# Experts chosen for eight token tiles in one pass instead of two halves, with redundant products in TensorE's wait

## The chip, the core and the metric

The kernel runs on one core of one Trainium2 chip, on all of the core's engines: TensorE (PE) for matrix products, VectorE (DVE) and ScalarE (ACT) for elementwise work, GpSimd (POOL) for a few elementwise steps and for indirect DMAs, SyncE (SP) for plain DMAs. The metric is the device time of one execution in microseconds; a lower time is better.

## What is computed

One block of a perceiver: 1024 rows (16 steps of 64) of 512 numbers go through a cross attention over a context, a linear attention with rotary features, and a feed-forward part. The feed-forward part is a causal self-attention with its projection, a layer norm, and a mixture of 16 experts of which each row takes two. The change lies between that projection and the experts:

```python
hidden_after_attn = hidden_states + proj_out
ln2 = _layernorm(hidden_after_attn, ln2_weight, ln2_bias).reshape(-1, H_)
T = ln2.shape[0]
logits = ln2 @ router_weight.T
probs = jax.nn.softmax(logits, axis=-1)
top_p, top_i = jax.lax.top_k(probs, TOP_K)
cap = int(np.ceil(T * TOP_K / E * CAP_FACTOR))
exp_idx = top_i.reshape(-1)
onehot = jax.nn.one_hot(exp_idx, E, dtype=jnp.int32)
pos = (jnp.cumsum(onehot, axis=0) * onehot).sum(-1) - 1
keep = pos < cap
buf = buf.at[exp_idx, pos_c].add(ln2[tok] * keep[:, None].astype(dtype))
h1 = jax.nn.gelu(jnp.einsum('ech,efh->ecf', buf, moe_w1))
h2 = jnp.einsum('ecf,ehf->ech', h1, moe_w2)
out_ent = h2[exp_idx, pos_c] * (gate * keep.astype(dtype))[:, None]
moe_out = jnp.zeros((T, H_), dtype).at[tok].add(out_ent)
return hidden_after_attn + moe_out.reshape(S_, B_, H_)
```

A row's place in its expert's buffer of 160 slots is the count of earlier rows that chose the same expert. So the places of a tile depend on the choices of all tiles before it.

## The kernel before

The program is written engine by engine. Each engine runs its own list in order, and semaphores tie the lists together. Rows are worked in NT = 8 tiles of 128; HT = 4 tiles are a half. The stages ahead of the change (cross attention, linear attention, self-attention) end at about 343 us, and the expert loop runs from about 398 us to the end. Between them lies the stretch that the change touches.

In it, for each tile r, TensorE makes the projection (line 774), VectorE adds the residual (line 1556) and normalises (lines 1185 to 1195, with GpSimd's power of -1/2 at line 1094 in the middle), TensorE transposes the tile (line 410), ScalarE applies weight and bias (line 871, four instructions) and TensorE multiplies by the router's weights (line 753, 16 columns). TensorE's steps are staggered by hand: in step n it makes the projection of tile n, the transposes of tile n-1 and the router product of tile n-2.

The choice of the experts is made in two halves of four tiles. `shifted(h)` waits for the half's four router products and subtracts each row's largest logit (lines 1506 and 1507); ScalarE takes the exponential (line 1051); `chosen_experts(h)` makes the probabilities, the two largest of each row with their indices (lines 1518 and 1521), the one-hot table and `both`, the sum of a row's two one-hots (line 1526). TensorE's `cumulate(h)` counts with a triangular and an all-ones matrix how many earlier rows chose each expert (lines 742 and 745). `positions(h)` (lines 1537 to 1550) makes from it the slots (`scat`, line 1544) and then, tile by tile, `onehot0`, the one-hot of the slots of expert 0.

Two things use the positions. TensorE's `hot(r)` (line 760) gathers expert 0's rows by products with `onehot0`, accumulated over the eight tiles in banks 0 to 3, so that the first expert needs no trip through memory. GpSimd scatters every row with its token number, gates and expert to the DRAM buffer `dispatched`, two indirect DMAs a tile (line 1155), sixteen in all. SP waits for all sixteen (line 372) and then loads the rows of expert 1 (lines 377 and 378), the metadata of all experts (lines 383 and 385), and later rows and weights (lines 377 to 398).

The order of the halves is written out: on VectorE `shifted(0)` stands behind the norm of tile 5 and `chosen_experts(0)` behind that of tile 6; `positions(0)` and the whole second half stand behind the norm of tile 7. On TensorE `cumulate(0)` stands ahead of the transposes of tile 7, and behind the last router product come `hot(0), hot(1), hot(2), cumulate(1), hot(3)` and then, through lines 848 and 849, `hot(4)` to `hot(7)`. Behind them stand the first expert's products (line 811 for layer 1, lines 820 to 833 for layer 2), with the transposes of expert 1's rows (`buf_t`, lines 410 and 795) in the middle of its layer 2. VectorE turns the metadata into gates and tokens in `slot_tables` (lines 1575 to 1582), behind the inputs of expert 1 and ahead of the outputs of expert 0.

Of the kernel before, what the change touches and what calls it, by code (L numbers as in the profile page):

```python
# [16 lines left out]
ALU = mybir.AluOpType  # L17
ACT = mybir.ActivationFunctionType
# [6 lines left out]
P = 128  # L25
# [22 lines left out]
CH = 4  # L48
# [14 lines left out]
def build(nc, x, ctx_nat, ctx_tr, phi, wq, wk, wv, wqkv, wout, wfq, wproj, wrouter, w1, w2, bv, vecs, consts, out):  # L63
    ctx = ExitStack()
    with ctx:
# [341 lines left out]
        def _(pe):  # L407
# [327 lines left out]

            pe.wait_ge(s["w_lo"], 5 * DK + 6 + REP)
            pe.wait_ge(s["d_hi"], 2 * CH)
            def cumulate(h):

                pe.wait_ge(s["r_tables"], 3 * h + 2)  # L740
                lo, hi = HT * h, HT * h + HT
                nc.tensor.matmul(bank[5 + 2 * h][:, lo * E:hi * E], tri16[:, :], both[:, lo * E:hi * E], start=True, stop=False)
                for r in range(hi - 1):
                    at = max(r + 1, lo)
                    last = nc.tensor.matmul(bank[5 + 2 * h][:, at * E:hi * E], ones16[:, :],
                                            both[:, r * E:(r + 1) * E].unsqueeze(1).broadcast_to([P, hi - at, E]),
                                            start=False, stop=(r == hi - 2))
                last.then_inc(s["r_cum"], 1)

            def router(r):  # L750
                wait(pe, "e_te", r + 1)
                for k in range(DK):
                    last = nc.tensor.matmul(bank[4 + 2 * (r // HT)][:, r * E:(r + 1) * E], z5T[r % 2][:, k * P:(k + 1) * P], WrT[:, k, :],
                                            start=(k == 0), stop=(k == DK - 1))
                last.then_inc(s["e_l"], 1)

            def hot(r):
                pe.wait_ge(s["r_hot"], r + 1)
                for k in range(DK):
                    last = nc.tensor.matmul(bank[k][:, 0:CAP], z5[:, r, k * P:(k + 1) * P], onehot0[:, r, :],  # L760
                                            start=(r == 0), stop=(r == NT - 1))
                return last

            for step in range(NT + 1):
                if step < NT:
                    r = step
# [96 lines left out]
        def _(act):  # L863
# [221 lines left out]
        def _(pool):  # L1085
# [61 lines left out]
            add_attention(1)  # L1147

            pool.wait_ge(s["zeroed"], 32)
            for h in range(2):  # L1150
                pool.wait_ge(s["r_tables"], 3 * h + 3)
                for r in range(HT * h, HT * h + HT):
                    for k in range(TOPK):
                        c = k * NT + r
                        pool.indirect_dma_start(
                            out=dispatched, out_offset=bass.IndirectOffsetOnAxis(ap=scat[:, c:c + 1], axis=0),
                            in_=z5w[:, r, :], in_offset=None, bounds_check=SLOTS - 1, oob_is_err=False,
                        ).then_inc(s["scattered"], 16)

            pool.wait_ge(s["m_gate"], 1)  # L1160
            pool.wait_ge(s["acc_sum0"], 16)
# [18 lines left out]
        def _(dve):  # L1180
# [318 lines left out]
            by_k = lambda t, at: t.rearrange("p (k r) -> p k r", k=TOPK)[:, :, at]  # L1499
            by_ke = lambda t, at: t.rearrange("p (k r e) -> p k r e", k=TOPK, e=E)[:, :, at, :]  # L1500

            def shifted(h):

                dve.wait_ge(s["e_l"], HT * h + HT)
                c, at = slice(HT * E * h, HT * E * (h + 1)), slice(HT * h, HT * h + HT)
                link(v.tensor_reduce(lmax[:, at], by(bank[4 + 2 * h][:, c], E), AX_X, ALU.max))
                v.tensor_tensor(by(lsh[:, c], E), by(bank[4 + 2 * h][:, c], E), lmax[:, at].unsqueeze(2).broadcast_to([P, HT, E]), ALU.subtract
                                ).then_inc(s["r_tables"], 1)

            def chosen_experts(h):  # L1510

                dve.wait_ge(s["d_exp"], CH + 1 + h)
                c, at = slice(HT * E * h, HT * E * (h + 1)), slice(HT * h, HT * h + HT)
                link(v.tensor_reduce(lsum[:, at], by(pexp[:, c], E), AX_X, ALU.add))
                link(v.reciprocal(lrec[:, at], lsum[:, at]))
                link(v.tensor_tensor(by(pr[:, c], E), by(pexp[:, c], E), lrec[:, at].unsqueeze(2).broadcast_to([P, HT, E]), ALU.mult))
# [7 lines left out]
                link(v.tensor_tensor(by_ke(onehot, at), by_k(idxf, at).unsqueeze(3).broadcast_to([P, TOPK, HT, E]),  # L1524
                                     iota[:, 0:E].unsqueeze(1).unsqueeze(1).broadcast_to([P, TOPK, HT, E]), ALU.is_equal))
                v.tensor_tensor(both[:, c], onehot[:, c], onehot[:, NT * E + HT * E * h:NT * E + HT * E * (h + 1)], ALU.add
                                ).then_inc(s["r_tables"], 1)
                v.tensor_copy(by_k(topp, at), first2(top8, at))
                v.tensor_copy(z5w[:, at, D + 1:D + 3].rearrange("p r k -> p k r"), first2(top8, at))
                v.tensor_copy(z5w[:, at, D + 3:DW].rearrange("p r k -> p k r"), first2(idx8[:, :], at)[:, 0:1, :])  # L1530

            def positions(h):

                dve.wait_ge(s["r_cum"], h + 1)
                at = slice(HT * h, HT * h + HT)
                count = bank[5 + 2 * h][:, HT * E * h:HT * E * (h + 1)].rearrange("p (r e) -> p r e", e=E)
                link(v.tensor_tensor(by_ke(picked, at), by_ke(onehot, at), count.unsqueeze(1).broadcast_to([P, TOPK, HT, E]), ALU.mult))
# [8 lines left out]
                for r in range(HT * h, HT * h + HT):  # L1546
                    ins = v.tensor_scalar(onehot0[:, r, :], iota, slotf[:, r:r + 1], None, ALU.is_equal)
                link(ins)
                for r in range(HT * h, HT * h + HT):
# [21 lines left out]

# [150 lines left out]
```

## Time and profile before

| | |
|---|---|
| Timed runs | median 683.42 us of 3 (681.86, 683.42, 683.79) |
| Profiled execution, its own time | 681.24 us |
| Its span, first to last instruction | 679.4 us |
| Mean granted clock of TensorE, as a share of full speed | 0.987 |
| TensorE busy | 637.9 us (94%) |
| VectorE, ScalarE, GpSimd busy | 432.4 us (64%), 288.4 us (42%), 112.9 us (17%) |

A page of the profile gives busy times and the granted clock in 40 slices of about 17 us. The 23rd slice, 374 to 391 us, is the one in which TensorE's granted clock is low. The other views used below are the chain of work that ended last (followed back from the last instruction to what released it), the timelines of the engines (instructions in order of time, equal ones merged), and sums over chosen stretches. All times in them count from the start of the span. A row of a timeline gives start, length, engine, line, operation, what it writes and reads, form and count, and in brackets the idle time before it with what ended that. The ends of products overlap the next ones, so the length of a single row of TensorE holds its own tail.

### The profile page before, as it was taken

The numbers are of one execution on the slowest core, as the hardware profiler recorded it, in microseconds if no ns is written. First come the engines' busy times: TensorE is split into PE (matmuls) and PEld (weight loads), VectorE is DVE, ScalarE is ACT, GpSimd is POOL, SyncE is SP. The second block draws the span as 40 slices with busy tenths as digits, with TensorE's granted clock in tenths as the row PEclk, the third lists the DMA queues.
The fourth block names the chain that finished last, engine by engine and source line by source line (L and its number), as shares of the span: only waits on it lengthen the run. The fifth ranks groups of instructions, "written<-read, shape, count | busy, mean of one in ns | idle before, by whom it ended". The sixth has DMA issues, their size and how long they took to land.

```text
span 679.4 us, 11428 instructions
## 1 busy us (share of the span) xinstructions
PE 637.9 (94%) x4079; PEld 502.0 (74%) x4079; DVE 432.4 (64%) x1051; ACT 288.4 (42%) x693; POOL 112.9 (17%) x110
## 2 busy tenths in 40 slices
PE   5889899999999999999899789999999999999994
PEld 4545658576776757889778777888888888888882
DVE  4338765665565557776866666666666666666662
ACT  3244312313132236532633344555555555555551
POOL 0211010120201000000202542211111111111111
PEclk9999999999999999999899699999999999999998
DMA  8999843527071500131704948888787888888811
GB/s 300 425 398 362 266 168 138 173 90 261 1 262 55 207 1 1 63 124 41 333 1 63 293 152 287 270 289 281 274 283 273 278 286 283 289 282 280 278 19 19
DMA packets 31512, 138.40 MB, mean 204 GB/s; under 512 B 9962, under 2 KB 11882, under 8 KB 24700
## 3 DMA queue, kind: packets, MB, share of 16 engines
q1 hardware_dynamic: 26076, 127.92, 51.8%
q0 software_dynamic: 5408, 10.11, 7.0%
q8 instruction: 18, 0.29, 0.2%
q14 instruction: 10, 0.08, 0.0%
HBM read 120.53 MB, written 18.95 MB: 205 GB/s over the span
## 4 chain that ended last, share of the span: by engine, by line
PE 59%; issue 25%; DVE 6%; POOL 3%; ACT 2%; POOLq 0%; DVEq 0%
PE bank L811 20%; PE bank L831 5%; PE bank L820 4%; PE bank L833 4%; PE bank L832 4%; PE bank L410 3%; PE bank L774 3%; PE bank L760 2%; PE bank L602 1%; PE bank L603 1%; PE bank L604 1%; POOL x_all L1112 1%; PE bank L473 1%; PE bank L486 1%; POOL rstd L1094 1%
## 5 line engine op out<-in xcount | busy, mean ns | idle before, releaser
L811 PE MATMUL bank<-scratch,stream 128*128 128x160 f32 x1024 | 143.7, 301 | 2.2 <-ACT scratch L1063 1.3
L811 PEld LDWEIGHTS bank<-scratch,stream 128*128 128x128 f32 x1024 | 141.1, 190 | 5.4 <-ACT scratch L1063 1.6
L1624 DVE TENSOR_TENSOR w2lo<-stream,w2hi 128x512 fp32r<-128x512 f32 x128 | 87.7, 685 | 41.0 <-ACT w2hi L1057 40.9
L1057 ACT ACTIVATE w2hi<-stream 128x512 fp32r<-128x512 f32 x128 | 77.1, 615 | 0.0
L1168 POOL DMA_INDIRECT out<-late,tokens x16 | 21.8, 1365 | 204.4 <-DVE late L1612 204.4
L831 PE MATMUL bank<-w2hi,h1hi 128*128 128x512 f32 x128 | 52.1, 407 | 0.0
L1626 DVE TENSOR_TENSOR h1lo<-scratch,h1hi 128x128 fp32r<-128x128 f32 x128 | 37.4, 292 | 20.7 <-ACT h1hi L1065 20.6
L833 PE MATMUL bank<-w2hi,h1lo 128*128 128x512 f32 x128 | 50.1, 392 | 0.0
L832 PE MATMUL bank<-w2lo,h1hi 128*128 128x512 f32 x128 | 49.9, 390 | 0.0
L1094 POOL TENSOR_TENSOR rstd<-ve,mhalf 128x1 f32<-128x1 f32 x24 | 13.2, 549 | 201.7 <-DVE ve L1191 201.7
L1612 DVE SCALAR_TENSOR_TENSOR late<-bank,stageB,late 32x512 f32<-32x512 f32 x48 | 35.9, 747 | 15.0 <-ACT late L1072 13.9
L1063 ACT ACTIVATE scratch<-bank 128x160 f32<-128x160 f32 x128 | 36.9, 288 | 16.8 <-PE bank L811 16.8
L865 ACT ACTIVATE stage<-bank 128x512 f32<-128x512 f32 x17 | 10.2, 600 | 73.8 <-PE bank L410 73.8
L1065 ACT ACTIVATE h1hi<-scratch 128x128 fp32r<-128x128 f32 x128 | 39.7, 310 | 4.1
L526 PE MATMUL bank<-WqkvHi,opThi 128*128 128x512 f32 x96 | 39.4, 410 | 1.0 <-DVE opTlo L1247 1.0
L528 PE MATMUL bank<-WqkvHi,opTlo 128*128 128x512 f32 x96 | 38.0, 395 | 0.0
L527 PE MATMUL bank<-WqkvLo,opThi 128*128 128x512 f32 x96 | 37.9, 395 | 0.0
L1594 DVE TENSOR_SCALAR scratch<-bank,vec 128x128 f32<-128x128 f32 x120 | 33.6, 351 | 6.0 <-PE bank L795 5.6
L831 PEld LDWEIGHTS bank<-w2hi,h1hi 128*128 128x128 f32 x128 | 24.1, 188 | 17.8 <-issue 13.4
L1075 ACT ACTIVATE late<-bank,stageB 128x512 f32<-128x512 f32 x16 | 11.0, 685 | 61.3 <-PE bank L833 61.3
L1173 POOL DMA_INDIRECT out<-late,tokens x16 | 30.3, 1894 | 15.5 <-ACT late L1075 15.2
L459 PE MATMUL bank<-stage,scratch 128*128 128x128 f32 x256 | 31.7, 277 | 0.7 <-ACT stage L865 0.7
(241 smaller groups left out, 1197.9 us busy)
## 6 DMA issues: line engine op xcount, KB each, us to landing
stream<-w SPq DMA_DIRECT2D x32, 2048.0 KB, 7.8
stream<-ctx_tr SPq DMA_DIRECT2D x8, 2048.0 KB, 7.8
stream<-ctx_nat SPq DMA_DIRECT2D x8, 2048.0 KB, 7.8
dispatched<-stageB SPq DMA_DIRECT2D x1, 5120.0 KB, 31.3
late<-dispatched SPq DMA_DIRECT2D x15, 256.0 KB
stream<-wqkv SPq DMA_DIRECT2D x1, 3072.0 KB, 24.5
stage<-phi SPq DMA_DIRECT2D x8, 256.0 KB, 7.7
out<-x_all SPq DMA_DIRECT2D x1, 2048.0 KB, 7.3
```

The source lines that it names most:

```text
L526: nc.tensor.matmul(psB[w], hi, WqkvHi[:, k, c], start=(k == 0), stop=False)
L527: nc.tensor.matmul(psB[w], hi, WqkvLo[:, k, c], start=False, stop=False)
L528: last = nc.tensor.matmul(psB[w], lo, WqkvHi[:, k, c], start=False, stop=(k == DK - 1))
L811: last = nc.tensor.matmul(bank[2 + f % 2][:, 0:CAP], W1[q][:, k, f * P:(f + 1) * P], bufT[q][:, k, :], start=(k == order[0]), stop=(k == o ...
L831: nc.tensor.matmul(out, h1hi[:, f, :], w2hi[:, f, :], start=(f == 0), stop=False)
L832: nc.tensor.matmul(out, h1hi[:, f, :], w2lo[:, f, :], start=False, stop=False)
L833: last = nc.tensor.matmul(out, h1lo[:, f, :], w2hi[:, f, :], start=False, stop=(f == FK - 1))
L1057: nc.scalar.activation(w2hi[:, f, :], W2[q][:, f, :], ACT.Copy).then_inc(s["m_w2hi"], 1)
L1063: nc.scalar.activation(h1T[:, f, :], bank[2 + f % 2][:, 0:CAP], ACT.Gelu_apprx_tanh).then_inc(s["m_act"], 1)
L1065: nc.scalar.activation(h1hi[:, f, :], h1T[:, f, 0:P], ACT.Copy).then_inc(s["m_h1hi"], 1)
L1624: v.tensor_tensor(w2lo[:, f, :], W2[q][:, f, :], w2hi[:, f, :].bitcast(F32), ALU.subtract).then_inc(s["m_w2lo"], 1)
L1626: v.tensor_tensor(h1lo[:, f, :], h1T[:, f, 0:P], h1hi[:, f, :].bitcast(F32), ALU.subtract).then_inc(s["m_h1lo"], 1)
```

## The change

The choice is made once, for all eight tiles. VectorE runs the eight residual sums and norms without tables in between and then `shifted()`, `chosen_experts()` and `positions()`, each over eight tiles; the one-hots of expert 0 are still built for four tiles at a time. ScalarE takes one exponential of all logits behind the last affine. TensorE has no `cumulate(0)` ahead of the transposes of tile 7; behind the last router product it runs `keep_clock(4)`, then one `cumulate()` over eight tiles, `keep_clock(1)`, and all eight `hot(r)`. `keep_clock` multiplies constants (the identity with 512 columns of the constants' tile, f32) into bank 7, which nobody reads afterwards before it is overwritten. GpSimd waits once, for all eight tiles' `scat`, and then issues the sixteen scatters. The router products of all tiles go to bank 4 and the counts to bank 5.

```diff
-            def cumulate(h):
+            def cumulate():
 
-                pe.wait_ge(s["r_tables"], 3 * h + 2)
-                lo, hi = HT * h, HT * h + HT
-                nc.tensor.matmul(bank[5 + 2 * h][:, lo * E:hi * E], tri16[:, :], both[:, lo * E:hi * E], start=True, stop=False)
+                pe.wait_ge(s["r_tables"], 2)
+                lo, hi = 0, NT
+                nc.tensor.matmul(bank[5][:, lo * E:hi * E], tri16[:, :], both[:, lo * E:hi * E], start=True, stop=False)
...
+            def keep_clock(times):
+
+                for _ in range(times):
+                    nc.tensor.matmul(bank[7][:, :], ident, cst[:, 0:512], start=True, stop=True)
...
-                if step == NT:
-                    cumulate(0)
...
             router(NT - 1)
-            hot(0), hot(1), hot(2), cumulate(1), hot(3)
+            keep_clock(4), cumulate(), keep_clock(1)
+            for r in range(HT):
+                hot(r)
...
-                if r == HT + 1 or r == NT - 1:
-                    h = r // (NT - 1)
-                    c = slice(HT * E * h, HT * E * (h + 1))
-                    act.wait_ge(s["r_tables"], 3 * h + 1)
-                    nc.scalar.activation(pexp[:, c], lsh[:, c], ACT.Exp).then_inc(s["d_exp"], 1)
+            act.wait_ge(s["r_tables"], 1)
+            nc.scalar.activation(pexp, lsh, ACT.Exp).then_inc(s["d_exp"], 1)
...
-            for h in range(2):
-                pool.wait_ge(s["r_tables"], 3 * h + 3)
-                for r in range(HT * h, HT * h + HT):
-                    for k in range(TOPK):
+            pool.wait_ge(s["r_tables"], 3)
+            for r in range(NT):
+                for k in range(TOPK):
...
-            def shifted(h):
+            def shifted():
 
-                dve.wait_ge(s["e_l"], HT * h + HT)
-                c, at = slice(HT * E * h, HT * E * (h + 1)), slice(HT * h, HT * h + HT)
+                dve.wait_ge(s["e_l"], NT)
+                c, at = slice(0, NT * E), slice(0, NT)
...
-            def chosen_experts(h):
+            def chosen_experts():
 
-                dve.wait_ge(s["d_exp"], CH + 1 + h)
+                dve.wait_ge(s["d_exp"], CH + 1)
...
-            def positions(h):
+            def positions():
 
-                dve.wait_ge(s["r_cum"], h + 1)
+                dve.wait_ge(s["r_cum"], 1)
...
-                for r in range(HT * h, HT * h + HT):
-                    ins = v.tensor_scalar(onehot0[:, r, :], iota, slotf[:, r:r + 1], None, ALU.is_equal)
-                link(ins)
-                for r in range(HT * h, HT * h + HT):
-                    v.scalar_tensor_tensor(out=onehot0[:, r, :], in0=iota, scalar=slotf[:, NT + r:NT + r + 1],
-                                           in1=onehot0[:, r, :], op0=ALU.is_equal, op1=ALU.add).then_inc(s["r_hot"], 1)
+                for tiles in (range(HT), range(HT, NT)):
+                    for r in tiles:
+                        ins = v.tensor_scalar(onehot0[:, r, :], iota, slotf[:, r:r + 1], None, ALU.is_equal)
+                    link(ins)
+                    for r in tiles:
+                        v.scalar_tensor_tensor(out=onehot0[:, r, :], in0=iota, scalar=slotf[:, NT + r:NT + r + 1],
+                                               in1=onehot0[:, r, :], op0=ALU.is_equal, op1=ALU.add).then_inc(s["r_hot"], 1)
...
-                if r == HT + 1:
-                    shifted(0)
-                if r == HT + 2:
-                    chosen_experts(0)
-            positions(0)
-            shifted(1), chosen_experts(1), positions(1)
+            shifted(), chosen_experts(), positions()
```

## Rows read from the trace of the kernel before

**Rows 1.** The chain that ended last: start us, us, what.

```profile
379.72 1.51 ACT stageB L871 x4
...
381.27 1.89 PE bank L753 x8
383.16 6.22 PE bank L760 x24
...
434.31 8.79 PE bank L811 x64
```

**Rows 2.** Timeline of TensorE: start us, us, line, operation, tiles, form, count, [idle before].

```profile
372.61 1.07 PE L774 MATMUL bank<-WprojHi,attnLo 128*128 128x512 f32 x4
...
378.58 1.10 PE L410 MATMUL bank<-cst,qbuf 128*128 128x128 f32 x4 [2.97 <-DVE qbuf L1195]
...
392.46 4.61 PE L760 MATMUL bank<-wloop,qbuf 128*128 128x160 f32 x32 [1.68 <-DVE wloop L1550]
...
412.62 0.60 PE L410 MATMUL bank<-cst,late 128*128 128x128 f32 x4
```

**Rows 3.** Timeline of VectorE, the tables of the second half and the metadata.

```profile
375.42 0.69 DVE L1556 TENSOR_TENSOR late<-bank,late 128x512 f32<-128x512 f32 x1
...
384.73 0.41 DVE L1518 MAX8 stageB<-stageB 128x8 f32<-128x16 f32 x4
...
385.88 0.17 DVE L1523 CAST stageB<-idx 128x8 f32<-128x8 uint32 x1
386.09 0.29 DVE L1524 TENSOR_TENSOR stageB<-stageB,cst 128x128 f32<-128x128 f32 x1
386.42 0.22 DVE L1526 TENSOR_TENSOR both<-stageB 128x64 bf16<-128x64 f32 x1
...
389.62 0.29 DVE L1537 TENSOR_TENSOR stageB<-stageB,bank 128x128 f32<-128x128 f32 x1 [2.66 <-PE bank L745]
...
415.53 0.24 DVE L1575 TENSOR_SCALAR stageB<-stageB 128x16 f32<-128x16 f32 x2
```

**Rows 4.** Stretches: us, busy (count) of PE, PEld, DVE, ACT, POOL; PEclk, DMA, GB/s.

```profile
330.50:331.00 0.50, 0.50 (x17) 0.50 (x20) 0.50 (x1) 0.43 (x1) 0.00 (x0) 0.84 1.08 459
334.00:334.50 0.50, 0.00 (x0) 0.00 (x0) 0.47 (x2) 0.50 (x2) 0.00 (x0) 0.75 0.76 328
374.80:378.50 3.70, 0.38 (x6) 0.19 (x5) 2.83 (x11) 0.86 (x3) 1.11 (x2) 1.00 0.86 314
378.50:379.00 0.50, 0.42 (x2) 0.43 (x3) 0.47 (x3) 0.00 (x0) 0.50 (x1) 0.63 1.07 459
388.50:389.00 0.50, 0.50 (x4) 0.50 (x4) 0.00 (x0) 0.00 (x0) 0.48 (x1) 0.63 1.03 380
403.50:407.00 3.50, 3.31 (x25) 3.07 (x23) 2.92 (x7) 2.97 (x10) 0.00 (x0) 1.00 0.60 100
```

**Rows 5.** Timelines of GpSimd (POOL) and of SyncE's queue (SPq).

```profile
391.71 0.97 POOL L1155 DMA_INDIRECT dispatched<-qbuf,scat  x1 [0.94 <-DVE scat L1544]
392.98 1.15 POOL L1155 DMA_INDIRECT dispatched<-qbuf,scat  x1 [0.30 <-issue]
...
400.81 0.97 POOL L1155 DMA_INDIRECT dispatched<-qbuf,scat  x1 [0.30 <-issue]
...
403.53 0.33 SPq L377 DMA_DIRECT2D late<-dispatched  x1
...
405.14 3.28 SPq L385 DMA_DIRECT2D stageB<-dispatched  x4
...
410.26 0.36 SPq L394 DMA_DIRECT2D stream<-w  x1
```

**Rows 6.** Timeline of TensorE at line 512.

```profile
51.54 1.88 PE L512 MATMUL bank<-stream,qbuf 128*128 128x512 f32 x4
```

**Rows 7.** Instructions of line 512: ns least/median/most, first and last start.

```profile
L512 PE MATMUL bank<-stream,qbuf x8: 592/593/697, 48.8 to 52.8; 128*128 128x512 f32 x8
```

**Rows 8.** DMA issues: tiles, queue, count, KB each, median us to landing.

```profile
stageB<-dispatched SPq DMA_DIRECT2D x4, 8.0 KB, 2.2
```

More of the change, by code:

```diff
@@ L737, in _ @@
             pe.wait_ge(s["d_hi"], 2 * CH)
-            def cumulate(h):
-                pe.wait_ge(s["r_tables"], 3 * h + 2)
-                lo, hi = HT * h, HT * h + HT
-                nc.tensor.matmul(bank[5 + 2 * h][:, lo * E:hi * E], tri16[:, :], both[:, lo * E:hi * E], start=True, stop=False)
+            def cumulate():
+                pe.wait_ge(s["r_tables"], 2)
+                lo, hi = 0, NT
+                nc.tensor.matmul(bank[5][:, lo * E:hi * E], tri16[:, :], both[:, lo * E:hi * E], start=True, stop=False)
                 for r in range(hi - 1):
                     at = max(r + 1, lo)
-                    last = nc.tensor.matmul(bank[5 + 2 * h][:, at * E:hi * E], ones16[:, :],
+                    last = nc.tensor.matmul(bank[5][:, at * E:hi * E], ones16[:, :],
                                             both[:, r * E:(r + 1) * E].unsqueeze(1).broadcast_to([P, hi - at, E]),
@@ L752, in router @@
                 for k in range(DK):
-                    last = nc.tensor.matmul(bank[4 + 2 * (r // HT)][:, r * E:(r + 1) * E], z5T[r % 2][:, k * P:(k + 1) * P], WrT[:, k, :],
+                    last = nc.tensor.matmul(bank[4][:, r * E:(r + 1) * E], z5T[r % 2][:, k * P:(k + 1) * P], WrT[:, k, :],
                                             start=(k == 0), stop=(k == DK - 1))
@@ L1149, in _ @@
             pool.wait_ge(s["zeroed"], 32)
-            for h in range(2):
-                pool.wait_ge(s["r_tables"], 3 * h + 3)
-                for r in range(HT * h, HT * h + HT):
-                    for k in range(TOPK):
[L1154 to L1158, printed above, removed]
+            pool.wait_ge(s["r_tables"], 3)
+            for r in range(NT):
+                for k in range(TOPK):
+                    c = k * NT + r
+                    pool.indirect_dma_start(
+                        out=dispatched, out_offset=bass.IndirectOffsetOnAxis(ap=scat[:, c:c + 1], axis=0),
+                        in_=z5w[:, r, :], in_offset=None, bounds_check=SLOTS - 1, oob_is_err=False,
+                    ).then_inc(s["scattered"], 16)
             pool.wait_ge(s["m_gate"], 1)
@@ L1500, in _ @@
             by_ke = lambda t, at: t.rearrange("p (k r e) -> p k r e", k=TOPK, e=E)[:, :, at, :]
-            def shifted(h):
-                dve.wait_ge(s["e_l"], HT * h + HT)
-                c, at = slice(HT * E * h, HT * E * (h + 1)), slice(HT * h, HT * h + HT)
-                link(v.tensor_reduce(lmax[:, at], by(bank[4 + 2 * h][:, c], E), AX_X, ALU.max))
-                v.tensor_tensor(by(lsh[:, c], E), by(bank[4 + 2 * h][:, c], E), lmax[:, at].unsqueeze(2).broadcast_to([P, HT, E]), ALU.subtract
+            def shifted():
+                dve.wait_ge(s["e_l"], NT)
+                c, at = slice(0, NT * E), slice(0, NT)
+                link(v.tensor_reduce(lmax[:, at], by(bank[4][:, c], E), AX_X, ALU.max))
+                v.tensor_tensor(by(lsh[:, c], E), by(bank[4][:, c], E), lmax[:, at].unsqueeze(2).broadcast_to([P, NT, E]), ALU.subtract
                                 ).then_inc(s["r_tables"], 1)
-            def chosen_experts(h):
-                dve.wait_ge(s["d_exp"], CH + 1 + h)
-                c, at = slice(HT * E * h, HT * E * (h + 1)), slice(HT * h, HT * h + HT)
+            def chosen_experts():
+                dve.wait_ge(s["d_exp"], CH + 1)
+                c, at = slice(0, NT * E), slice(0, NT)
                 link(v.tensor_reduce(lsum[:, at], by(pexp[:, c], E), AX_X, ALU.add))
                 link(v.reciprocal(lrec[:, at], lsum[:, at]))
-                link(v.tensor_tensor(by(pr[:, c], E), by(pexp[:, c], E), lrec[:, at].unsqueeze(2).broadcast_to([P, HT, E]), ALU.mult))
-                for r in range(HT * h, HT * h + HT):
+                link(v.tensor_tensor(by(pr[:, c], E), by(pexp[:, c], E), lrec[:, at].unsqueeze(2).broadcast_to([P, NT, E]), ALU.mult))
+                for r in range(NT):
                     ins = v.max(top8[:, 8 * r:8 * r + 8], pr[:, E * r:E * r + E])
                 link(ins)
-                for r in range(HT * h, HT * h + HT):
+                for r in range(NT):
                     ins = v.max_index(idx8[:, 8 * r:8 * r + 8], top8[:, 8 * r:8 * r + 8], pr[:, E * r:E * r + E])
@@ L1523, in chosen_experts @@
                 link(v.tensor_copy(by_k(idxf, at), first2(idx8[:, :], at)))
-                link(v.tensor_tensor(by_ke(onehot, at), by_k(idxf, at).unsqueeze(3).broadcast_to([P, TOPK, HT, E]),
-                                     iota[:, 0:E].unsqueeze(1).unsqueeze(1).broadcast_to([P, TOPK, HT, E]), ALU.is_equal))
-                v.tensor_tensor(both[:, c], onehot[:, c], onehot[:, NT * E + HT * E * h:NT * E + HT * E * (h + 1)], ALU.add
+                link(v.tensor_tensor(by_ke(onehot, at), by_k(idxf, at).unsqueeze(3).broadcast_to([P, TOPK, NT, E]),
+                                     iota[:, 0:E].unsqueeze(1).unsqueeze(1).broadcast_to([P, TOPK, NT, E]), ALU.is_equal))
+                v.tensor_tensor(both[:, c], onehot[:, c], onehot[:, NT * E:2 * NT * E], ALU.add
                                 ).then_inc(s["r_tables"], 1)
@@ L1530, in chosen_experts @@
                 v.tensor_copy(z5w[:, at, D + 3:DW].rearrange("p r k -> p k r"), first2(idx8[:, :], at)[:, 0:1, :])
-            def positions(h):
-                dve.wait_ge(s["r_cum"], h + 1)
-                at = slice(HT * h, HT * h + HT)
-                count = bank[5 + 2 * h][:, HT * E * h:HT * E * (h + 1)].rearrange("p (r e) -> p r e", e=E)
-                link(v.tensor_tensor(by_ke(picked, at), by_ke(onehot, at), count.unsqueeze(1).broadcast_to([P, TOPK, HT, E]), ALU.mult))
+            def positions():
+                dve.wait_ge(s["r_cum"], 1)
+                at = slice(0, NT)
+                count = bank[5][:, 0:NT * E].rearrange("p (r e) -> p r e", e=E)
+                link(v.tensor_tensor(by_ke(picked, at), by_ke(onehot, at), count.unsqueeze(1).broadcast_to([P, TOPK, NT, E]), ALU.mult))
                 link(v.tensor_reduce(by_k(pos, at), by_ke(picked, at), AX_X, ALU.add))
@@ L1545, in positions @@
                 link(v.tensor_scalar(by_k(slotf, at), by_k(t16, at), float(NO_SLOT), None, ALU.add))
-                for r in range(HT * h, HT * h + HT):
-                    ins = v.tensor_scalar(onehot0[:, r, :], iota, slotf[:, r:r + 1], None, ALU.is_equal)
-                link(ins)
-                for r in range(HT * h, HT * h + HT):
-                    v.scalar_tensor_tensor(out=onehot0[:, r, :], in0=iota, scalar=slotf[:, NT + r:NT + r + 1],
-                                           in1=onehot0[:, r, :], op0=ALU.is_equal, op1=ALU.add).then_inc(s["r_hot"], 1)
+                for tiles in (range(HT), range(HT, NT)):
[5 more added lines that the diff above has]
+                                               in1=onehot0[:, r, :], op0=ALU.is_equal, op1=ALU.add).then_inc(s["r_hot"], 1)
             dve.wait_ge(s["e_z3"], NT)
```

## The prediction

> **What bounds the kernel now.** I read the page first: TensorE is busy 94% of the span, so only a stretch where it waits, or runs at the lower of its two clock levels, can give or take time. Then the chain of work that ended last. From 379 to 398 us it runs through the last ScalarE affine, the last router product, the one-hot products of line 760 and the tables [rows 1]; from there it is the expert loop, TensorE without a gap. Thus what counts is when the last one-hot product ends (now 392.46 + 4.61 = 397.07 us [rows 2]) and whether the first expert pair then finds its rows and its metadata.
>
> The timelines show why it ends there. The last projection ends at 372.61 + 1.07 = 373.68 [rows 2]. VectorE takes it up at 375.42 only, because the tables of the first half stand ahead of it, and so the last transposes begin at 378.58 after 2.97 us of idle time [rows 2, 3]. The granted clock fell in that pause: 1.00 until 378.5, a mean of 0.63 in the next half microsecond, so the step from 2.4 to 1.2 GHz lies at 378.63; the same reading puts the way back at 388.87 [rows 4]. In between lie the last transposes, the routers (1.89 us for the last) and the one-hot products of tiles 0 to 2: 6.22 us for 24 instructions [rows 1], against 4.61 us for 32 at full clock [rows 2]. VectorE had the second half's `both` at 386.42 + 0.22 = 386.64, yet waited 2.66 us for the cumulation, which stands behind those products in TensorE's order [rows 3]. That wait is what the change can win; the one-hot products that filled it are what it gives up.
>
> **The change, part by part.** Times are those of the profiled execution.
>
> *Last tile earlier.* Without the first half's tables, line 1556 of tile 7 starts at 373.72 and not at 375.42: 1.70 us less, and the transposes start at 376.88. This is sure, as GpSimd's and VectorE's steps behind it stay the same.
>
> *Clock up to the last router.* TensorE has still nothing dense between 373.68 and the end of the router, so I take the fall as it was, at 378.63. The transposes then run at full clock (half of 1.10, 0.55, and about 0.05 until ScalarE starts), the affine takes 1.51, the last router at half clock 1.89 [rows 1, 2]: 376.88 + 0.60 + 1.51 + 0.07 + 1.89 = 380.95, where it now is 383.16. Bounds: 380.0 with the clock held (router 0.95), 381.46 with the fall ahead of the transposes.
>
> *Tables of eight tiles.* From the router's end to `both` it now takes 386.64 - 383.16 = 3.48 us for four tiles. An operation on 128 elements costs 0.29 where 64 cost 0.22 [rows 3]: six of these (three of them sums and maxima, the exponential among the six by the same price, an estimate) add 0.42, the one-hot table of 256 elements 0.14, four more maxima 0.41, four more index searches 385.88 - 385.14 = 0.74. Sum 3.48 + 1.71 = 5.2, so `both` is there at 386.15. The operations saved (a second reciprocal, a second set of small copies) lay in VectorE's slack but for the 1.70 us above.
>
> *Redundant products ahead of the cumulation.* Four products of 128 x 512 f32 are eight instructions. Line 512 has the same shape: four instructions in 1.88 us, the last with 0.59 of its own, so 0.43 from one to the next [rows 6, 7]; eight cost 3.44 us at full clock, 6.88 at half. TensorE runs them in order, so the cumulation waits for them. At full clock they hide in the wait for `both`; at half throughout they end at 387.83, 1.7 us after it. What the rows show of the way back up: after the fall at 378.63 the one-hot products ran densely for 5.7 us (383.16 to 388.87) before it; after an earlier fall at 330.84 dense products ran 3.4 us before it, at 334.25 [rows 4]. With 3.4 us, 49% of the products is done and the rest takes 1.74 us: 386.1. With 5.7 us it is 83% and 0.58 us: 387.2. I take the middle, 386.65; the cumulation starts there and, being up to twice as wide as the one that now ends 0.24 us after the one-hot products (389.38 to 389.62), takes 0.4: 387.05.
>
> *Positions.* Now 392.46 - 389.62 = 2.84 us from the cumulation to the first product of the second half [rows 2, 3]. Two operations grow from 128 to 256 elements, 0.14 each; the one-hots are still built four at a time. First one-hot product at 387.05 + 0.05 + 3.12 = 390.2. The single redundant product there, 0.86 us (1.72 at half), hides in this wait; without that cover it would be paid whole.
>
> *All eight one-hot tiles behind the positions.* 2 x 4.61 = 9.22 us at full clock: they end at 399.4, against 397.07. **+2.4 us**, rounded up. This is the price of the change: 4.61 us of products that lay in a wait are now in the open, against some 2.2 us that the cumulation comes earlier.
>
> *Scatters, and what waits for them.* GpSimd's sixteen scatters now all wait for one `scat`. The second eight start 391.71 - 389.62 = 2.09 us after the cumulation's end; they run 400.81 - 391.71 = 9.10 us for seven steps, 1.30 a step [rows 5]. Of sixteen: first at 387.1 + 2.09 + 0.28 = 389.5, last at 409.0. The gated load of the first rows on SP started 403.53 - 400.81 = 2.72 us after the last scatter: 411.7, 8.2 us later than now. Behind that wait on SP's queue stand the rows of expert 1, the metadata and the weights of expert 2. The rows move at once: 100 GB/s over 403.5 to 407.0 is 350 KB, the 320 KB of rows and some metadata [rows 4], so about 3.3 us: 415.0. TensorE comes to their transposes at 412.62 + 2.4 = 415.0 [rows 2]: just covered. The last of the metadata's four small loads is issued within the last 0.82 us, a quarter, of a row that ends at 408.42, and such a load lands 2.2 us later [rows 5, 8]: 409.8 to 410.6, so 6.3 to 7.1 us behind 403.53; I take 6.6: 418.3. VectorE reads it at 415.53 + 2.4 = 417.9 [rows 3]: **0.4 us late**, on the way to expert 0's gates, ScalarE and the next products. The weights of expert 2, issued at 410.26, are read by the products at 434.31 [rows 1, 5]; 8 us later still leaves them 16 us. If that cover were gone, the loop would wait for the difference once.
>
> **Sum:** +2.4 + 0.4 = +2.8 us. On the profiled execution (681.24 us, a span of 679.4 and 1.84 around it) 684.1 us. The three timed runs have a median of 683.42, 2.2 above it, for a reason the one trace doesn't show; on that base it is 686.2, my forecast.
>
> **The rivals.**
>
> *The clock holds (not slower).* The pause of TensorE shrinks from 2.97 to under 2 us, and after a pause of 1.68 us in the present trace the products of line 760 run at full clock, 0.144 us each [rows 2]. If the clock is at 2.4 GHz when the four products start, they vanish in the wait for `both`: router 380.0, `both` 385.2, cumulation 385.6, first product 388.8, end 398.0, +1.0 and the same 0.4 for the metadata: 682.6, or 684.8 on the median, within the bound. It decides at the start of the four products. Against it: the fall at 378.63 followed 3.7 us with 0.38 us of products [rows 4], and transposes and narrow router products after it didn't bring the clock back.
>
> *A second fall.* From about 386 to 390.2 TensorE has only the cumulation and one product of 0.86 us. If the clock drops there, the first 3.4 to 5.7 us of one-hot products do half the work: 1.7 to 2.9 us more, +5.1 in all: 688.5. For it: the sparse stretch of rows 4; against it: the redundant product itself, which is more than ran in 374.8 to 378.5.
>
> *Scatters that GpSimd can't issue.* Sixteen in a row, beside one-hot building on VectorE twice as long. The scatter at 392.98, issued while VectorE built one-hots, took 1.15 us where its neighbours took 0.97 [rows 5]. Were all so slow, 15 x 0.18 = 2.7 us would be added to rows and metadata: +5.5, 688.9. It decides if the metadata comes later than VectorE's need, and that margin is already used up. The Trainium skill (SBUF — State Buffer, "SBUF: two separate sides") says more: a DMA issued by GpSimd can't write its descriptors while a VectorE operation holds their shared port, 620 ns becoming 3100. By that ratio, an estimate, the three or four scatters beside the one-hots would cost some 8 to 10 us more, and the sum would be near 696; the 0.18 us of the row speaks against that.
>
> **How the numbers follow.** Chances: the forecast 0.55, the clock held 0.20, a second fall 0.18, slow scatters 0.05, others 0.02. The range takes in the held clock, on a base that varies by 1.9 us among the runs shown, and the second fall: 683.0 to 689.0. A difference of 0.3%, 2.05 us, is about what can be told from none. The forecast at +2.8 leaves a part within it; the held clock lies within it, with a little faster; the rest is slower: faster 0.06, within 0.23, slower 0.71.
>
> **What would show it.** Line 1556 of tile 7 at 373.7 and the last transposes at 376.9; a low clock over the last router and the start of the redundant products, and its end within them; the cumulation behind them and not behind VectorE's `both`; 64 instructions of line 760 in one stretch of 9.3 us that ends at 399 to 400; the last scatter near 409; VectorE waiting for the metadata and not for the transposes of expert 1; the loop otherwise as before. I am wrong if the clock stays at 1.00 from 374 to 386, if it drops again ahead of the one-hot products, or if the expert loop itself changes its pace.

## The result

The changed kernel takes 687.24 us (median of 7 runs, 685.67 to 688.75) against 683.51 us for the kernel before (7 runs). The ratio is 1.0058, with a 95% interval of 1.0046 to 1.0071: 4.0 us slower (3.1 to 4.9); the medians alone differ by 3.7. Forecast were 686.2 us, 683.0 to 689.0, and +2.8 us.

The profiled execution took 687.27 us, with a span of 685.5. It reaches the end of the last projection at 374.56 + 1.08 = 375.64 us, 1.96 us later than in the trace of before (373.68, [rows 2]), though nothing is changed up to there. So the two traces are compared from that point on. From it to the end of the span were 679.4 - 373.68 = 305.7 us and are now 685.5 - 375.64 = 309.9: +4.1 us, in line with the timed runs. The timeline of TensorE in the changed kernel:

```profile
374.56 1.08 PE L779 MATMUL bank<-WprojHi,attnLo 128*128 128x512 f32 x4
...
378.83 0.66 PE L410 MATMUL bank<-cst,qbuf 128*128 128x128 f32 x4 [1.96 <-DVE qbuf L1196]
...
381.09 1.89 PE L753 MATMUL bank<-WrT,stageB 128*128 128x16 f32 x8 [0.41 <-ACT stageB L876]
382.82 5.53 PE L767 MATMUL bank<-cst 128*128 128x512 f32 x8
388.19 0.22 PE L742 MATMUL bank<-both,tri 128*128 128x128 bf16 x1
...
391.76 8.96 PE L760 MATMUL bank<-wloop,qbuf 128*128 128x160 f32 x64 [2.18 <-DVE wloop L1552]
...
417.66 0.66 PE L410 MATMUL bank<-cst,late 128*128 128x128 f32 x4 [1.24 <-DMA late<-dispatched]
```

The redundant products (line 767) stand between router and cumulation, and all eight one-hot tiles stand in one row of 8.96 us that ends at 400.72, 25.08 us after the last projection. In [rows 2] that was 23.39: +1.7 us. The last row is new: TensorE waits 1.24 us for the rows of expert 1, where the row at 412.62 in [rows 2] had no wait. Stretches of the same trace (columns as in [rows 4]) show the clock:

```profile
379.50:380.00 0.50, 0.50 (x6) 0.50 (x5) 0.00 (x0) 0.47 (x2) 0.07 (x1) 0.74 1.02 426
380.00:386.50 6.50, 6.09 (x17) 3.92 (x17) 2.94 (x25) 3.67 (x7) 0.00 (x0) 0.50 1.03 256
386.50:387.00 0.50, 0.50 (x3) 0.26 (x2) 0.47 (x6) 0.00 (x0) 0.00 (x0) 0.94 1.11 205
387.00:400.00 13.00, 10.82 (x74) 9.18 (x73) 6.92 (x29) 0.00 (x0) 6.96 (x7) 1.00 0.45 146
```

It falls at 379.74 and is back at 386.56, within the redundant products, and it stays up under the one-hot products. VectorE, then GpSimd and SP, then the chain of work that ended last:

```profile
375.68 0.69 DVE L1558 TENSOR_TENSOR late<-bank,late 128x512 f32<-128x512 f32 x1 [0.99 <-PE bank L779]
...
387.60 0.29 DVE L1527 TENSOR_TENSOR both<-stageB 128x128 bf16<-128x128 f32 x1
...
388.66 0.42 DVE L1538 TENSOR_TENSOR stageB<-stageB,bank 128x256 f32<-128x256 f32 x1 [0.52 <-PE bank L745]
...
421.56 0.26 DVE L1572 TENSOR_SCALAR stageB<-stageB 128x16 f32<-128x16 f32 x2 [0.86 <-DMA stageB<-dispatched]
```

```profile
391.21 1.10 POOL L1156 DMA_INDIRECT dispatched<-qbuf,scat  x1 [11.64 <-DVE scat L1545]
...
411.24 1.08 POOL L1156 DMA_INDIRECT dispatched<-qbuf,scat  x1 [0.31 <-issue]
...
414.06 0.33 SPq L377 DMA_DIRECT2D late<-dispatched  x1
...
415.68 3.46 SPq L385 DMA_DIRECT2D stageB<-dispatched  x4
```

```profile
390.06 0.18 DVE scat L1545
...
411.24 2.75 DMA dispatched<-qbuf,scat
...
418.65 2.89 DMA stageB<-dispatched
421.54 0.02 issue
421.56 0.26 DVE stageB L1572 x2
```

Here the reader sees what sets the end. The chain no longer goes through the one-hot products: it leaves VectorE at `scat`, goes through the sixteen scatters, SP's loads and the landing of the metadata at 421.54, and comes back to VectorE at 421.56. In [rows 3] the metadata's reader, at 415.53, had no wait; it stood 41.85 us after the last projection and now stands 45.92: +4.1 us, the whole loss. Of this 1.7 us is the one-hot products, and 2.4 is what the late scatters put on top. Two waits show it: TensorE's 1.24 us for the rows, which holds up VectorE's work on them too, and then VectorE's 0.86 us for the metadata, the later of the two. Behind them the loop is as it was. TensorE's next long row, here and then in the kernel before, is

```profile
425.47 6.79 PE L816 MATMUL bank<-scratch,stream 128*128 128x160 f32 x48 [2.27 <-ACT scratch L1065]
```

```profile
419.43 6.79 PE L811 MATMUL bank<-scratch,stream 128*128 128x160 f32 x48 [1.33 <-ACT scratch L1063]
```

and from its start to the end of the span both traces take 260.0 us.

### The profile page after: what moved, and what is told of

It reads as the page before. It is cut to its first block, busy times and chain, and to the rows that moved or that the text cites. A ratio compares the mean times of both kernels' runs of the same rounds, so it can differ in the third digit from the quotient of the medians.

```text
span 685.5 us, 11421 instructions
## 1 busy us (share of the span) xinstructions
PE 640.8 (93%) x4085; PEld 500.9 (73%) x4085; DVE 430.3 (63%) x1033; ACT 288.7 (42%) x692; POOL 113.6 (17%) x110
## 4 chain that ended last, share of the span: by engine, by line
PE 56%; issue 26%; DVE 5%; POOL 4%; ACT 2%; DMA 1%; SPq 1%; POOLq 1%; DVEq 0%
PE bank L816 19%; PE bank L836 4%; PE bank L825 4%; PE bank L838 4%; PE bank L837 4%; PE bank L410 3%; PE bank L779 3%; POOL dispatched L1156 2%; PE bank L602 1%; PE bank L603 1%; PE bank L604 1%; POOL x_all L1114 1%; PE bank L486 1%; POOL rstd L1096 1%; DVE WqkvLo L1409 1%
## 5 line engine op out<-in xcount | busy, mean ns | idle before, releaser
L1074 ACT ACTIVATE late<-bank,stageB 32x512 f32<-32x512 f32 x16 | 10.9, 678 | 52.1 <-DVE stageB L1584 50.3
```

## The experiments

Three theories. A: the sixteen scatters, late by eight microseconds, and the rows and metadata behind them set the end, ahead of the one-hot products. B: the one-hot products in the open set it. C: the clock in TensorE's pauses is what either kernel loses. Ratios are against the kernel before, run beside each; 0.001 is 0.68 us.

| Run | Ratio (95% interval) | us |
|---|---|---|
| the change | 1.0058 (1.0046 to 1.0071) | +4.0 |
| e1 without redundant products | 1.0068 (1.0053 to 1.0083) | +4.6 |
| e2 two more behind the one-hots | 1.0080 (1.0058 to 1.0102) | +5.5 |
| e3 eight scatters | 1.0032 (1.0022 to 1.0042) | +2.2 |
| e4 before, products in the first wait | 0.9969 (0.9956 to 0.9982) | -2.1 |
| e5 before, products in both waits | 0.9943 (0.9924 to 0.9961) | -3.9 |
| e6 eight scatters, no products | 1.0060 (1.0041 to 1.0080) | +4.1 |
| e7 e2 and products in a later pause | 1.0081 (1.0062 to 1.0101) | +5.5 |
| e8 the change, clock held up to the tables | 1.0068 (1.0055 to 1.0082) | +4.6 |
| e9 before, scatters all at once | 1.0105 (1.0085 to 1.0126) | +7.2 |
| e10 e8 with eight scatters | 1.0037 (1.0024 to 1.0050) | +2.5 |
| e11 the change, products in every pause | 1.0056 (1.0042 to 1.0070) | +3.8 |
| e12 e11 with eight scatters | 1.0009 (0.9999 to 1.0020) | +0.6 |

**One part alone: the scatters (e9).**

```diff
 for h in range(2):
-    pool.wait_ge(s["r_tables"], 3 * h + 3)
+    pool.wait_ge(s["r_tables"], 6)
```

> The kernel before, and of the change only GpSimd's part: all sixteen scatters wait for the second half's slots. Theory A: the last scatter comes some 10 us later (411 in place of 400.8), the rows at 417 in place of 407 and the metadata at 421, against needs at 412.6 and 415.5: +5 us. Theory B (the scatters hide): 0 to +0.4 us.

Measured: +7.2 us. TensorE's timeline, and stretches with the clock:

```profile
419.36 1.11 PE L410 MATMUL bank<-cst,late 128*128 128x128 f32 x4 [5.70 <-DMA late<-dispatched]
```

```profile
415.00:418.50 3.50, 0.00 (x0) 0.00 (x0) 0.00 (x0) 0.00 (x0) 0.00 (x0) 1.00 0.47 96
418.90:422.30 3.40, 2.94 (x10) 2.56 (x11) 1.57 (x6) 0.00 (x0) 0.00 (x0) 0.50 0.50 32
425.70:429.00 3.30, 1.26 (x10) 1.22 (x10) 2.92 (x5) 3.24 (x9) 0.00 (x0) 1.00 0.96 412
429.20:432.50 3.30, 3.30 (x14) 3.30 (x13) 2.86 (x8) 2.60 (x7) 3.00 (x2) 0.50 1.04 442
```

GpSimd's part alone makes a wait of 5.70 us for the rows; nothing hides it. It costs more than the 5 us of theory A. VectorE reads the metadata 47.6 us after the last projection (376.24 here), 5.8 later than in the kernel before. And for a reason that I had not put into the price more is lost behind it: in the pauses that the late data makes the clock falls twice more (a granted 0.50 in the second and fourth row). The first lies in the shadow of the metadata, for which VectorE still waits 0.90 us; in the second, 48 products of line 811 take 8.46 us in place of 6.79, 1.7 us more.

**The scatters taken away (e3), and the products (e1, e6).** e3:

```diff
-    for k in range(TOPK):
+    for k in range(1):
...
-sp.wait_ge(s["scattered"], 16 * NT * TOPK)
+sp.wait_ge(s["scattered"], 16 * NT)
```

> The changed kernel with the scatters of the second choice left out (eight in place of sixteen), so the second choice's gates and rows never reach the experts. The last scatter comes some 10.7 us earlier. Theory A: both waits vanish, -2 to -2.4 us against the changed kernel, and the rest over the kernel before, about 1.7 us, is the one-hot products. Theory B: at most -0.4 us.

Measured: +2.2 us over the kernel before, 1.8 us under the change. In e3 SP loads the rows at 404.74, and neither line 410 nor the metadata's reader has a wait any more:

```profile
417.74 0.60 PE L410 MATMUL bank<-cst,late 128*128 128x128 f32 x4
...
420.65 0.24 DVE L1572 TENSOR_SCALAR stageB<-stageB 128x16 f32<-128x16 f32 x2
```

The edit also halves what the scatters move, not only the time that they take to issue; e9, which moves all of it late, speaks for the lateness.

e1, and with e3's edit too e6:

```diff
-            keep_clock(4), cumulate(), keep_clock(1)
+            cumulate()
```

> The changed kernel without its five redundant products. Theory A (the end of the stretch is set by the sixteen scatters, the rows and the metadata behind them): the cumulation comes 0.4 us earlier, the one-hot products run at half clock for their first 3.4 to 5.7 us and end 1 to 3 us later, and of that only what exceeds the 2.4 us by which the metadata is late now can show: -0.4 to +0.7 us against the changed kernel. Theory B (the one-hot products in the open set the end): +1.3 to +3 us.

> The changed kernel with eight scatters (the second choice's left out) and without redundant products, the fourth corner beside the changed kernel and the two runs that took away one of the two. Theory A: the products are worth little with sixteen scatters because the metadata is later than the one-hot products; with eight nothing hides them, and their lack costs 2.7 us (one-hot products ending at 403.4 in place of 400.7) against the run with eight scatters, so about +4.9 us against the kernel before. Theory B: the same small difference as with sixteen scatters, +0.6 us, about +2.8 us.

Measured: +4.6 and +4.1 us. In e1, TensorE's timeline and the stretch, then the metadata's reader in e1 and in e6:

```profile
391.68 11.73 PE L760 MATMUL bank<-wloop,qbuf 128*128 128x160 f32 x64 [3.14 <-DVE wloop L1552]
```

```profile
380.50:397.00 16.50, 7.87 (x36) 7.67 (x37) 10.32 (x58) 3.10 (x6) 4.66 (x5) 0.50 0.65 164
```

```profile
421.84 0.24 DVE L1572 TENSOR_SCALAR stageB<-stageB 128x16 f32<-128x16 f32 x2
```

```profile
422.33 0.25 DVE L1572 TENSOR_SCALAR stageB<-stageB 128x16 f32<-128x16 f32 x2
```

Without the products the clock stays low for 17 us and the one-hot tiles take 11.73 us in place of 8.96. With sixteen scatters that costs 0.6 us, less than the intervals can tell; with eight it costs 4.1 - 2.2 = 1.9 us (2.7 expected). The traces say it more sharply. In e1 and e6 the reader has no wait and stands 46.27 us after the last projection (375.57 and 376.06): without redundant products the one-hot products set the end, with either number of scatters. In the changed kernel, where the data sets it, the reader stands at 45.92, in e3 at 420.65 - 376.90 = 43.75. So of 2.8 us of TensorE's time 0.35 show with sixteen scatters and 2.5 with eight; the rest lies in the shadow of the scatters: theory A, against theory B.

**More work on TensorE's path (e2, e7).**

```diff
             last.then_inc(s["m_bufT"], 1)
+            keep_clock(2)
             layer1(0, 0, first=True)
```

> The changed kernel with two more redundant products between the last one-hot product and the first expert, 1.7 us of TensorE on the path of the products. Theory A: the load of the rows (TensorE now waits 1.24 us for it) and the metadata swallow it, 0 to +0.3 us against the changed kernel, and the wait for the rows is gone. Theory B: +1.7 us.

Measured: +5.5 us, 1.5 over the change, with intervals that overlap. By its number this is theory B's forecast and a miss for A, whose other sign failed too: line 410 still waits 1.00 us for the rows. VectorE's timeline in e2, TensorE's row behind it, and the stretch where the clock fell again:

```profile
422.45 0.26 DVE L1573 TENSOR_SCALAR stageB<-stageB 128x16 f32<-128x16 f32 x2 [1.17 <-DMA stageB<-dispatched]
```

```profile
426.38 8.46 PE L816 MATMUL bank<-scratch,stream 128*128 128x160 f32 x48 [2.59 <-ACT scratch L1066]
```

```profile
427.80:431.00 3.20, 3.20 (x14) 3.20 (x13) 2.79 (x7) 2.59 (x7) 2.90 (x2) 0.50 1.01 430
```

VectorE still waits 1.17 us for the metadata, so in this trace the two products lay in its shadow. What rose is something else: the metadata is read 422.45 - 375.63 = 46.8 us after the last projection, 0.9 later than in the changed kernel, and behind it 48 products take 8.46 us in place of 6.79, as the clock is low at their start. e7 put three products into that pause (ahead of the third block of layer 1 of expert 1):

```diff
                 for f in range(FK):
+                    if isinstance(i, int) and i == 0 and q == 1 and f == 2:
+                        keep_clock(3)
```

> The changed kernel with the two products behind the last one-hot product, as in the earlier run, and three more in TensorE's pause within layer 1 of expert 1, where the clock had fallen at 427.8 us in that run. Theory A: the 1.7 us behind the one-hot products are swallowed by the waits for rows and metadata, and what that run lost was the clock: equal to the changed kernel, within 0.5 us, about +4 us against the kernel before. Theory B: the 1.7 us stay, about +5.5 us.

Measured: +5.5 us, again theory B's number and not A's +4, so the edit didn't bring it back. Its profiled execution, with no such fall, is its shortest (686.50 us, mean clock 0.989); the runs of 688.3 to 689.3 us have a mean clock of 0.986. That fits a fall in another pause, but those runs left no trace, and why the metadata came later stays unknown too: what e2 and e7 lost stays open. Theory A rests on e1, e3, e6 and e9.

**The clock in the kernel before (e4, e5).** e4 has the first two edits, e5 all three (both add `keep_clock` as the changed kernel has it; a second argument is the bank):

```diff
-                    cumulate(0)
+                    cumulate(0), keep_clock(3)
...
-            router(NT - 1)
+            keep_clock(1), router(NT - 1)
...
-            hot(0), hot(1), hot(2), cumulate(1), hot(3)
+            hot(0), hot(1), hot(2), cumulate(1), hot(3), keep_clock(2, 6)
```

> The kernel before, halves and order as they were, with three redundant products behind its first cumulation and one ahead of the last router product. Theory A has no part in it. If the low clock is what the first half's order suffers from, the granted clock stays at 1.00 from 374 to 390, the last router ends 1.5 us earlier, the three one-hot tiles take 3.5 in place of 6.2 us, the second cumulation starts some 4 us earlier: -3 to -4.5 us against the kernel before. If the clock costs little there: 0 to +0.3 us.

> The kernel before with the redundant products of the earlier run (three behind its first cumulation, one ahead of the last router product) and two more in the second wait, behind the one-hot product of tile 3. In the earlier run the clock fell at 391.7 us, in that second wait, and the last four one-hot tiles took 6.3 us in place of 4.6. Theory C (the low clock is the loss of the kernel before in this stretch): no fall between 374 and 400, the one-hot tiles back at 4.6 us, 1.7 us less than that run, so about -3.8 us against the kernel before. If only the sum of waits counts: no better than that run, about -2.1 us.

Measured: -2.1 and -3.9 us. The first is short of the 3 to 4.5 us expected: a miss. Its ratio is over runs of 679.1 to 682.2 us, and the trace is one of 681.81. TensorE's timeline and the stretch in e4, then in e5 with the clock of the whole stretch:

```profile
391.44 6.29 PE L760 MATMUL bank<-wloop,qbuf 128*128 128x160 f32 x32 [1.87 <-DVE wloop L1555]
```

```profile
391.50:395.00 3.50, 3.50 (x14) 3.50 (x15) 0.77 (x3) 0.00 (x0) 2.59 (x4) 0.53 0.73 270
```

```profile
384.46 3.51 PE L760 MATMUL bank<-wloop,qbuf 128*128 128x160 f32 x24
...
391.69 4.61 PE L760 MATMUL bank<-wloop,qbuf 128*128 128x160 f32 x32
```

```profile
374.00:400.00 26.00, 24.20 (x152) 19.34 (x151) 18.43 (x89) 7.48 (x19) 15.27 (x16) 1.00 0.83 249
```

In e4 the products moved the fall from 378.6 into the second wait, and the last four tiles paid for it. With products there too, nothing between 374 and 400 us runs at 1.2 GHz: three one-hot tiles in 3.51 us against 6.22 in [rows 1]. e5 (679.67 us) beats both kernels: in the kernel before, theory C holds.

**The clock in the changed kernel (e8, e10, e11, e12).** e8, and e11 with the last edit changed to five and three; e10 and e12 are the same with e3's edit:

```diff
+                if step == NT:
+                    keep_clock(2)
                 if 1 <= step <= NT:
...
-            router(NT - 1)
-            keep_clock(4), cumulate(), keep_clock(1)
+            keep_clock(1), router(NT - 1)
+            keep_clock(4), cumulate(), keep_clock(1)
```

> The changed kernel with three redundant products more, two in TensorE's pause ahead of the last transposes and one ahead of the last router product. If the clock then holds, the last router product is done 0.95 us earlier, the four products behind it hide in the wait for the tables, and the cumulation comes 1.3 us earlier; the one-hot products, the scatters, the rows and the metadata all move by that: -1.3 us against the changed kernel, +2.7 us against the kernel before. By the prediction's own price for a held clock: +1.4 us against the kernel before.

> The same with eight scatters (the second choice's left out). Without the scatters' wait only the one-hot products in the open remain as a loss, and the held clock as a gain: the run with eight scatters less 1.3 us, about +0.9 us against the kernel before, and some 4.5 us behind the kernel before with products in both waits, which is the 4.6 us of four one-hot tiles that the change puts in the open. If the one-hot products cost less than that, it comes near that kernel, at -2 to -3.9 us.

> The changed kernel with products in every pause: two ahead of the last transposes, one ahead of the last router product, five (not four) ahead of the cumulation, three (not one) behind it. In the run with three products ahead of the tables alone the clock fell at 391.6 us instead, in the pause behind the cumulation, and the eight one-hot tiles took 10.6 us in place of 9.0. With no fall before 430: one-hot products end 24.0 us after the last projection (25.1 in the changed kernel, 25.7 in that run), scatters 1.1 us earlier than in the changed kernel: -1.1 us against the changed kernel, about +2.9 us against the kernel before. If the order of the scatters alone sets the end, the same -1.1 us; if the clock is of no use here, +4 us or more.

> The same with eight scatters (the second choice's left out). Nothing but the one-hot products' place is then worse than in the kernel before with products in both waits (-3.9 us): one-hot products end 24.0 us after the last projection against 19.9 there, so about +0.2 us against the kernel before, 4.1 us behind that kernel.

Measured: +4.6, +2.5, +3.8 and +0.6 us. The first is a miss: TensorE's timeline and the stretches of e8

```profile
391.45 10.63 PE L760 MATMUL bank<-wloop,qbuf 128*128 128x160 f32 x64 [2.18 <-DVE wloop L1554]
```

```profile
374.00:391.50 17.50, 13.74 (x68) 8.22 (x66) 10.43 (x56) 5.92 (x13) 3.07 (x4) 1.00 0.78 192
391.50:395.00 3.50, 3.50 (x14) 3.50 (x15) 2.90 (x11) 0.00 (x0) 2.58 (x4) 0.51 0.42 158
```

show the fall moved to the start of the one-hot products, which take 10.63 us. The same happened in e10, a miss too, where the tiles took 10.5 us. e11 was to gain 1.1 us on the change and doesn't show it (+3.8, +2.9 expected). It holds the clock there, and then loses it further on, in the pause that the late metadata makes:

```profile
390.88 8.96 PE L760 MATMUL bank<-wloop,qbuf 128*128 128x160 f32 x64 [0.47 <-DVE wloop L1554]
...
416.91 0.66 PE L410 MATMUL bank<-cst,late 128*128 128x128 f32 x4 [1.37 <-DMA late<-dispatched]
...
424.42 8.46 PE L818 MATMUL bank<-scratch,stream 128*128 128x160 f32 x48 [1.97 <-ACT scratch L1067]
```

```profile
424.60:428.00 3.40, 3.40 (x14) 3.40 (x14) 3.11 (x8) 2.77 (x8) 1.88 (x2) 0.50 0.96 407
```

e12 takes that cause away too, and there the clock holds from 374 to 430 us:

```profile
374.00:430.00 56.00, 52.19 (x323) 40.37 (x321) 34.98 (x124) 22.70 (x60) 14.15 (x12) 1.00 0.66 194
```

So e11 and e12 tell the causes apart: the second eight scatters cost 3.8 - 0.6 = 3.2 us, with the fall in the pause that they lengthen. Theory C holds in the changed kernel only without them: e12 is 1.6 us under e3, e11 0.2 under the change, less than the intervals can tell. What is left to e5, 0.6 + 3.9 = 4.5 us with the clock held in both, is mostly the place of the one-hot tiles: they end 398.60 - 374.57 = 24.0 us after the last projection in e12 and 396.30 - 376.39 = 19.9 in e5, 4.1 us apart, where four tiles take 4.61.

## Why the prediction was right, and where it was not

The direction, the size (+2.8 against +4.0) and the range held. Step by step, from the end of the last projection (373.68 there, 375.64 here):

- *Last tile earlier*: right. Line 1558 starts 0.04 us after it, the transposes 3.19 (3.20 forecast).
- *Clock up to the last router*: right in its sum. The fall came at 4.10 us (4.95 taken), the router ended at 382.98, 7.34 (7.27).
- *Tables*: 4.9 us to `both`, 5.2 forecast. Maxima and indices of eight tiles cost less than twice those of four.
- *Redundant products*: right, with some luck. They ended at 382.82 + 5.53 = 388.35, 0.46 us after `both` at 387.60 + 0.29 (0.5 forecast). But they took 5.4 us from the router's end, not 5.7, as the clock came back 3.6 us after that end, near the shorter of my two lengths and not in the middle; the margin stayed because the tables were shorter by as much.
- *One-hot tiles in the open*: right, a little oversized. First product at 16.12 (16.5), eight tiles in 8.96 us (9.22): +1.7 us in place of +2.4.
- *Scatters and what waits for them*: the mechanism was right, the term mis-sized, +2.4 us in place of +0.4. The last scatter came at 35.60 (35.3), SP's first load 2.82 us later (2.72 taken); but the rows were there 417.66 - 414.06 = 3.6 us after that load began, not 3.3, and the metadata 421.54 - 414.06 = 7.5 us after it, outside the 6.3 to 7.1 that I gave. The last of its four loads was issued at 418.65, 4.6 us behind the first, as I had it (4.1 to 4.9); but it took 2.89 us to land, where I put in 2.2, the median of the four. And as the one-hot products ended sooner, TensorE and VectorE were ready sooner. So the rows, just covered in the forecast, were 1.24 us late: TensorE waited for expert 1's rows as well, which my signs had not. Near a margin that I put at zero, each half microsecond showed whole.

One reading of the prediction was wrong, with little harm to the sum. It has dense products run for 3.4 us up to the clock's return at 334.25; but in that row of [rows 4], 334.00:334.50, TensorE is idle. In the kernel before, the products behind the fall at 330.84 had ended at 333.84:

```profile
330.46 3.38 PE L718 MATMUL bank<-stage,wloop 64*64 64x128 f32 x64
```

So 3.4 us lay between fall and return, but products filled only 3.0 of them.

The two errors of the sum pull in opposite directions: -0.7 and +2.0 us. The forecast's likeliest course was right, and what set the end was not the term that I called the price of the change but the one that I called 0.4 us late. Both are real; the scatters' wait merely ends last. The median's surplus over the profiled execution of before, which I couldn't explain, may lie ahead of this stretch: in the traces of the same kernels up to there the last projection ends between 374.2 and 376.9 us, and the first trace, at 373.7, was the earliest.

The rivals. *The clock holds* was priced at +1.4 us; e11, where it held up to 424 us, measured +3.8. That price carried the same mis-sized term, and e11 has the fall at 424 besides, 8.46 - 6.79 = 1.7 us: with both taken away, e12 gives +0.6. *A second fall* was priced at 1.7 to 2.9 us; it wasn't in the changed kernel's trace, but e8 shows it at the forecast place, 10.63 - 8.96 = 1.7 us. *Scatters that GpSimd can't issue* didn't come true: a step took (411.24 - 391.21) / 15 = 1.34 us against 1.30 [rows 5]. The Trainium skill (SBUF — State Buffer, "SBUF: two separate sides") has a DMA issued by GpSimd take about 3100 ns in place of 620 while a VectorE copy holds the port that the two share. The trace shows nothing of that size: the three scatters beside the one-hots took 1.10, 1.07 and 1.01 us, most others 0.97, the longest 1.38. My estimate of 8 to 10 us for it wasn't worked out by the ratio, as I wrote, but by the difference of the two times, 2.48 us for each of three or four scatters.

## What to carry to other kernels

A step that gates a queue of DMAs has two ends: ask when the last of the queue lands, not only what the next product does. To issue half the scatters early was worth 7.2 us in the kernel before (e9), where the shorter way to the last tile's transposes gave 1.7. And where a pause of TensorE can't be removed, redundant products in *every* pause of the stretch held the clock (e5, e12); where one pause was left bare, the fall moved into it (e4, e8).

## What was not expected

The clock fell in pauses that I took for harmless. In e8 TensorE waited 1.43 us for the tables and, with 1.1 us of products in between, 2.18 us for the one-hots, and fell; in e11 it fell around a pause of 1.97 us within expert 1's first layer, though the products before it had run 2.44 us without a wait. In each case the level stayed at 1.2 GHz for 3.4 us, under products without a gap, and cost 1.7 us. The length of a pause alone doesn't tell: in the changed kernel the pause of 2.27 us at the same place as e11's brought no fall. In e1, where almost nothing ran between 383 and 391.7 us, the way back came 5.7 us into the one-hot products.
